# Where a batch's probabilities are transposed, and where GpSimd takes the next row's mean, in a fused cross-attention and ternary FFN kernel

### Which function is being tuned?

```python
# x: (8, 512, 512)   ctx: (8, 64, 512)   w1, w2: (2048, 512)   w3: (512, 2048)
scores = einsum('bsd,bmd->bsm', layernorm(x), ctx) / sqrt(512)     # masked by batch
x = x + einsum('bsm,bmd->bsd', softmax(scores), ctx)               # x1
y = layernorm(x)
def linear_bit(x, w, g):
    x = g * x * rsqrt(mean(x * x) + 1e-8)
    scale = 127 / clip(max(abs(x), axis=-1), 1e-4)
    xq = clip(round(x * scale), -128, 127) / scale
    s = mean(abs(w))
    return xq @ (round(tanh(w / s)) * arctanh(s)).T
h = silu(linear_bit(y, w1, g1)) * linear_bit(y, w2, g2)
return x + linear_bit(h, w3, g3)
```

### What was edited?

On TensorE `attention_probT` moves in slot 1 from ahead of the third chunk `up(t, 2, q)` to behind that chunk and the last two quarters of the down projection. On ScalarE the copy of its result, also called `attention_probT`, moves from ahead of the third Silu to behind the third Silu and `quantize_3` (in the first batch, where `quantize_3` comes later, to behind the third Silu alone). On GpSimd `stage_a_mean` of tile t+2 is put ahead of `stage_h_root` of tile t-1, and gets a wait for the variance of the tile before, which reads the one buffer `anm`.

```diff
@@ -464,6 +464,7 @@
                 pool.wait_ge(s_x1_made, t + 1)
                 if later(t):
                     pool.wait_ge(s_a_ga, 2 * t)
+                    pool.wait_ge(s_a_vs, t)
                 pool.nop(nofuse=True)
                 nc.gpsimd.tensor_scalar(anm[:, :], x1sum[:, j:j + 1], -1.0 / D, 0.0, ALU.mult, ALU.add).then_inc(s_a_nm, 1)
 
@@ -594,9 +595,10 @@
                     gain_3(t - 1, 3, (j - 1) % 2)
                     if first and j == 1:
                         attention(1)
-                    stage_h_root(t - 1, (j - 1) % NZ)
                 if ahead:
                     stage_a_mean(t + 2, (j + 2) % TPB)
+                if not (first and j == 0):
+                    stage_h_root(t - 1, (j - 1) % NZ)
                 if not (last and j == TPB - 1):
                     quantize_12(t + 1)
                     if first and j == 0:
@@ -775,8 +777,6 @@
                     weight_abs(2, stageA, 0, s_w3_abs)
                 if first and j == 1:
                     attention_exp(1)
-                if attn and j == 1:
-                    attention_probT(b + 1)
                 if first and j == 1:
                     logs(2, 3, 2)
                     table(3, ACT.Silu)
@@ -794,6 +794,8 @@
                         quantize_3(t - 1, h, (j - 1) % 2)
                 if busy:
                     silu(t, 2, j % NZ)
+                if attn and j == 1:
+                    attention_probT(b + 1)
                 if first and j == 0:
                     weight_abs(2, stageA, 1, s_w3_abs)
                     attention_half(1)
@@ -1244,8 +1246,6 @@
                         attention_scores(a)
                 if first and j == 1:
                     weight_total(2, s_w3_abs, WC)
-                if attn and j == 1:
-                    attention_probT(a)
                 if attn and j == 2:
                     attention_readout(a, 1)
                 up(t, 2, q)
@@ -1255,6 +1255,8 @@
                     attention_scores(a)
                 if attn and j == 0 and not first:
                     attention_turn(a)
+                if attn and j == 1:
+                    attention_probT(a)
                 up(t, 3, q)
                 if first and j == 0:
                     attention_turn(a)
```

### What did one profiled run look like?

How to read it: one execution, slowest core, us unless ns; L and a number is a source line. 1 busy time by engine, 2 the same in 40 slices (tenths; PEclk the granted TensorE clock), 3 DMA queues, 4 the chain that set the end, 5 groups by cost and what they waited for, 6 DMA issues and landing times.

```text
span 454.4 us, 8236 instructions
## 1 busy us (share of the span) xinstructions
PE 396.6 (87%) x1854; PEld 176.2 (39%) x1854; DVE 400.7 (88%) x927; ACT 342.7 (75%) x615; POOL 342.7 (75%) x539
## 2 busy tenths in 40 slices
PE   7226553799999999999999999999999999999994
PEld 6002221244444444344434444444344444444442
DVE  3799776789999999999999999999999999999863
ACT  1586545987898879986998699878988796777752
POOL 0168758788878888788878887888778887888860
PEclk9655695999999999999999999999999999999999
DMA  6999821444668436734674467644684425454531
GB/s 265 396 375 412 292 103 23 126 107 100 92 180 198 92 95 173 191 86 115 184 170 96 115 117 206 151 99 109 167 191 92 101 63 114 90 109 95 128 70 46
DMA packets 110503, 67.44 MB, mean 148 GB/s; under 512 B 100752, under 2 KB 100880, under 8 KB 106768
## 3 DMA queue, kind: packets, MB, share of 16 engines
q1 hardware_dynamic: 110480, 67.19, 56.6%
HBM read 34.14 MB, written 8.39 MB: 94 GB/s over the span
## 4 chain that ended last, share of the span: by engine, by line
PE 54%; DVE 16%; ACT 10%; issue 10%; DMA 3%; POOL 3%; SPq 1%; DVEq 1%; POOLq 0%; ACTq 0%
PE S L1180 33%; PE DN L1209 16%; DVE stageB L920 4%; DVE hm L926 4%; DMA X<-in_w1T 3%; PE R L1159 3%; ACT stageB L695 2%; ACT L650 2%; ACT prob L650 2%; ACT sg L703 2%; DVE X L960 1%; POOL W2q L574 1%; ACT junk_x L673 1%; PE R L1134 1%; ACT W1q L724 1%
## 5 line engine op out<-in xcount | busy, mean ns | idle before, releaser
L525 POOL TENSOR_TENSOR stageB<-stageB,g3b 128x512 f32<-128x512 f32 x128 | 163.8, 1287 | 34.1 <-DVE stageB L920 28.8
L1180 PE MATMUL S<-W2q,q12T 128*128 128x512 f16 x512 | 134.8, 387 | 3.0 <-DVE W2q L995 2.6
L1180 PE MATMUL S<-W1q,q12T 128*128 128x512 f16 x512 | 135.1, 388 | 0.3 <-ACT sg L703 0.2
L1209 PE MATMUL DN<-W3q,stageB 128*128 128x512 f16 x512 | 125.7, 379 | 3.9 <-DMA stageB<-stageB 3.1
L703 ACT ACTIVATE sg<-S,asc 128x512 f32<-128x512 f32 x128 | 86.8, 681 | 24.3 <-PE S L1180 19.8
L920 DVE TENSOR_TENSOR stageB<-sg,S 128x512 f32<-128x512 f32 x128 | 85.7, 676 | 16.9 <-ACT sg L703 10.5
L926 DVE TENSOR_REDUCE hm<-stageB 128x1 f32<-128x512 f32 x128 | 86.2, 675 | 0.2 <-POOL stageB L525 0.2
L695 ACT ACTIVATE stageB<-stageB,hf 128x1024 f16<-128x1024 f32 x64 | 69.9, 1141 | 8.9 <-DVE hf L946 8.9
L1180 PEld LDWEIGHTS S<-W2q,q12T 128*128 128x128 f16 x512 | 50.0, 99 | 68.0 <-DVE W2q L995 4.0
L1180 PEld LDWEIGHTS S<-W1q,q12T 128*128 128x128 f16 x512 | 48.9, 99 | 67.7 <-ACT sg L703 10.3
L1209 PEld LDWEIGHTS DN<-W3q,stageB 128*128 128x128 f16 x512 | 49.0, 98 | 64.9 <-DMA stageB<-stageB 4.1
(11 more groups left out here) (115 smaller groups left out, 424.2 us busy)
## 6 DMA issues: line engine op xcount, KB each, us to landing
xTs<-in_xT SPq DMA_DIRECT2D x8, 1024.0 KB, 6.9
X<-in_x SPq DMA_DIRECT2D x8, 1024.0 KB, 6.2
out_x<-X SPq DMA_DIRECT2D x32, 256.0 KB, 2.7
X<-in_w1T SPq DMA_DIRECT2D x4, 1024.0 KB, 12.5
stageB<-in_w2T SPq DMA_DIRECT2D x4, 1024.0 KB, 20.5
X<-in_w3T SPq DMA_DIRECT2D x4, 1024.0 KB, 9.3
ctxr<-in_ctx SPq DMA_DIRECT2D x16, 128.0 KB, 3.0
ctxc<-in_ctx SPq DMA_DIRECT2D x8, 128.0 KB, 4.0
```

Of the source, the lines that this page charges most:

```text
L525: nc.gpsimd.tensor_tensor(gh[q][:, part], hp[:, part], g3b[:, part], ALU.mult).then_inc(s_gh_made, 1)
L1180: mm = nc.tensor.matmul(bank[n % 2][:, :], q12T[q][:, i * KD + k, :], w[:, n, k, :], start=(k == 0), stop=(k == KD - 1))
L1209: mm = nc.tensor.matmul(DN[:, :], q3T[:, k, :], W3q[:, k, :], start=(k == 0), stop=(k == KH - 1))
```

### How fast was the old version?

| | before |
|---|---|
| time, median of 3 runs | 456.91 us (455.36 to 456.97) |
| the profiled execution: its time / its span | 456.24 us / 454.4 us |
| mean granted TensorE clock | 0.944 |
| TensorE busy | 396.6 us, 87% |
| VectorE busy | 400.7 us, 88% |
| ScalarE busy | 342.7 us, 75% |
| GpSimd busy | 342.7 us, 75% |

### Did it help?

New time over old: 1.0056, so slower.

The kernel with the change takes 459.25 us (median of 8 runs, 458.12 to 459.82), against 456.62 us before (8 runs, 455.30 to 457.02): ratio 1.0056, 95% interval 1.0040 to 1.0073. It is slower by 2.6 us.

The account below looks back on a forecast made before the run. It took TensorE to be busy 46.90 of 48.00 us in a loop batch, lacking nearly only a 1.08 us wait for ScalarE's exponentials. Terms of +0.6 and -0.7 us summed to about 0: 456.6 us, range 453.2 to 458.4 us.

Parts of the forecast that it names:

- the +0.6 us of the sum: Loop, second slot: TensorE's 1.08 us wait moves to the readout, which starts 0.1 us later; six times that, +0.6 us.
- the step that failed: First and third slots: GpSimd waits for the new rows' sums, codes up to 1.1 us later; counted as nothing.
- the earlier mean gains nothing in the loop: First slot: ScalarE, freed of its 1.71 us wait for the mean, then waits for TensorE's scores; nothing gained.
- Its way to a slower kernel: Third slot: later codes reach TensorE too late; 0.5 us a batch, 459.5 us; chance of slower by over 0.5%: 0.12.
- 0.7 us for the first batch: First batch, where ScalarE carries the chain: its 0.68 us wait for the mean goes, -0.7 us once.

### Why was the prediction wrong?

The main cause of the measured outcome: in the first slot of a batch GpSimd's mean, taken ahead of the root, waits 0.90 us for sums that VectorE has yet to make. This shifts GpSimd's work so that it runs at the same time as VectorE operations that can't run beside it, and the exponentials start 0.75 us later in a batch. A batch takes 49.05 us in place of 48.19 us, and the kernel 459.25 us in place of 456.62 us. With the mean put back behind the root in the first slot alone, a batch took 48.30 us and the kernel 457.02 us against 456.95 us before.

Point by point:

- The prediction said that TensorE's wait of 1.08 us for ScalarE's exponentials, ahead of the transposes of the probabilities, would move to the readout and not go away, as the copy is now behind ScalarE's two quantizations, and that the readout would be 0.1 us later in a batch. This held where the transposes and the copy were moved alone: TensorE waited 0.81 us at the readout and a batch took 48.30 us, 0.11 us more than before; six times that is the +0.6 us of the sum. In the whole change the readout was 0.90 us late, by the step that failed below.
- It said that the earlier mean gains nothing in the loop, because ScalarE then waits for TensorE's scores. This held too: that wait grew from 0.54 to 0.97 us, and the moment after it kept its place in the batch (213.10 and 214.58 us, 1.48 us apart like the batches' starts).
- It saw that GpSimd would wait for the new rows' sums and that the codes behind it would be up to 1.1 us late in the first and third slots, and said "I count nothing for that". This is the step that failed. The codes were 0.93 us late in the first slot, and the term was 0.75 us a batch (49.05 us against the 48.30 us with the mean put back in the first slot) where it was put at zero. With the mean moved alone a batch took 49.05 us as well, 0.86 us more than before. The prediction looked only at who waits for the codes, and not at what GpSimd does behind them: its gain of the first chunk slid from 0.81 us ahead of VectorE's two gain products to 0.12 us behind their start, and the pair took 2.43 us in place of 1.66 us. The next gain was 0.77 us late, because GpSimd got to it no sooner and VectorE's product for it was no sooner done, and then the softmax's subtraction took 1.42 us in place of 0.73 us because it ends only once GpSimd's gains are over.
- Its way to a slower kernel named 459.5 us, near the measured time, but by another mechanism: codes that reach TensorE too late in the third slot. With the mean still early in the third slot and put back in the first, the third slot's codes were 1.36 us late, and yet a batch took 48.30 us, as with the mean nowhere early. So the third slot costs nothing that is seen, and that the figure lay near the measured time is luck.
- It took off 0.7 us for the first batch, because ScalarE's wait of 0.68 us for the mean goes. The wait did go, but no gain shows behind it. After it ScalarE stood 1.19 and 1.42 us for TensorE's up projections, and from the moment at which it was free for that step (91.45 us before, 90.34 us after) to the loop's first context transposes it took 19.24 us before and 20.38 us after. Whether the term is zero is open: the kernel after and the one with the mean put back in the loop's first slots have the same program up to there, and their profiled executions reach that point at 110.72 and 108.81 us, a scatter larger than the term.
- Its sums are slightly off: 0.1 us below the 456.91 us measured before is 456.8 us and not 456.6, and 0.5 us in six batches on top of 456.6 us is 459.6 us and not 459.5. Neither changes the verdict on a step.

That the softmax's subtraction on VectorE and the gains on GpSimd exclude each other is shown by two things. The subtraction ended 0.29 us behind the end of GpSimd's pair of gains both before and after. And with GpSimd's last gain held back until the subtraction was done, it took 0.42 us and a batch 48.00 us, and the kernel 454.77 us (459.25 us with the change as it was).

The Trainium skill, page "SBUF — State Buffer", section "SBUF: two separate sides", says that VectorE and GpSimd share one pair of ports and that it is an exclusive lock: of a VectorE operation with two SBUF inputs and a GpSimd operation that reads SBUF, the one that starts first holds the pair for its whole instruction. The traces agree: the subtraction and the gain products have two tensors in SBUF, and whichever of them met a gain that had begun was held (the subtraction 1.42 us beside it and 0.42 us alone, a gain product 1.76 us beside it and 0.75 us ahead of it), while the addition that reads PSUM took 0.41 us and the maximum with one source 0.42 us beside the same gains.

What was not tried: to take away the clash with the first slot's gain products alone. How much of the lateness goes through it, and how much would have stayed on GpSimd without it, is open: the run with the mean put back took away the 0.90 us wait and the clash together. An estimate from the rows: with a gain of 1.27 us in place of 1.76, GpSimd would have been done with it at 216.53 us, and its work up to the next gain took 1.62 us before and 1.23 us after, so GpSimd would still have come to that gain 0.28 to 0.67 us late in place of 0.77 us.

### What carries over to other kernels?

When an operation is moved ahead on one engine, look up when its input is made. If it comes later than the operation's new turn, the wait is put on all that stands behind it, and the slack has to be found for each of those and not for the next result alone. On GpSimd and VectorE, also ask which pairs of operations then fall together: lateness that no one waits for can still cost by a collision. And where a short VectorE operation with two SBUF tensors starts a long chain (here a subtraction ahead of the exponentials), a wait that holds GpSimd's next long operation back until it is done can pay for itself: 0.72 us of waiting on GpSimd took 1.05 us off a batch.

### What did the runs show of the hardware?

The collision works both ways. In the first slot after, GpSimd's gain, which starts just behind the first of VectorE's gain products, took 1.76 us in place of 1.27 us, and then VectorE's second product had to wait for it (1.76 us). GpSimd's smallest operations feel it too: the power of one column per partition took 0.94 us beside VectorE's gain products before (at 214.80 us) and 0.55 us after (at 217.70 us), where these were over. In a trace such a hold shows as a longer operation and not as idle time ahead of it: the subtraction is one row of 0.42, 0.73 or 1.42 us, with no releaser named.
